# First image in two row tiles, second image moved forward, and another order of loads and stores in the opening of a vision layer

**Profiler page.** How to read it: one execution, slowest core, us unless ns; L and a number is a source line. 1 busy time by engine, 2 the same in 40 slices (tenths; PEclk the granted TensorE clock), 3 DMA queues, 4 the chain that set the end, 5 groups by cost and what they waited for, 6 DMA issues and landing times.

```text
span 1479.1 us, 34197 instructions
## 1 busy us (share of the span) xinstructions
PE 1403.7 (95%) x11780; PEld 1302.3 (88%) x11780; DVE 1146.2 (77%) x2700; ACT 461.3 (31%) x1554; POOL 398.1 (27%) x372
## 2 busy tenths in 40 slices
PE   2799999999999999978999999999999999999996
PEld 1688889888888889978999999999999999999994
DVE  3777787777777777778888878887888788877875
ACT  2256655556555566573200110001100110011000
POOL 1555555555555555542000000000000000000001
PEclk9899999999999999997999999999999999999998
DMA  7644544455555554343100000000000000000000
GB/s 221 153 99 107 122 114 114 115 123 116 123 123 119 119 118 100 75 136 109 37 8 1 7 7 7 0 7 7 7 0 7 7 7 0 7 7 7 7 1 14
DMA packets 88715, 90.99 MB, mean 62 GB/s; under 512 B 13164, under 2 KB 83375, under 8 KB 88671
## 3 DMA queue, kind: packets, MB, share of 16 engines
q1 hardware_dynamic: 72779, 70.17, 19.5%
q10 hardware_dynamic: 13716, 13.73, 3.8%
q0 software_dynamic: 2176, 6.50, 1.5%
HBM read 39.99 MB, written 8.43 MB: 33 GB/s over the span
## 4 chain that ended last, share of the span: by engine, by line
PE 81%; DVE 6%; issue 4%; ACT 4%; DMA 2%; POOL 2%; SPq 1%; ACTq 0%; DVEq 0%; POOLq 0%
PE bank L1551 36%; PE bank L1160 13%; PE bank L1596 12%; PE bank L1236 4%; PE bank L1252 3%; PE bank L1211 3%; ACT prob L800 3%; PE bank L1220 2%; PE bank L1142 2%; DVE masked L967 1%; DVE xn L943 1%; PE bank L1584 1%; PE bank L1569 1%; PE bank L467 1%; DVE x_lo L950 1%
## 5 line engine op out<-in xcount | busy, mean ns | idle before, releaser
L1551 PE MATMUL bank<-me,mx_hi 128*128 128x384 f32 x2048 | 533.3, 342 | 0.0
L1551 PEld LDWEIGHTS bank<-me,mx_hi 128*128 128x128 f32 x2048 | 371.1, 189 | 20.4 <-DVE mx_lo L448 0.3
L1434 DVE SCALAR_TENSOR_TENSOR part<-bank,share,part 128x384 f32<-128x384 f32 x448 | 275.9, 617 | 111.5 <-PE bank L1551 98.0
L1551 PE MATMUL bank<-me,mx_lo 128*128 128x384 f32 x1024 | 345.4, 337 | 0.0
L707 POOL TENSOR_TENSOR rotated<-own_part,other_part 128x512 f32<-128x512 f32 x128 | 162.6, 1293 | 252.9 <-DVE other_part L960 163.2
L1477 DVE SCALAR_TENSOR_TENSOR out_part<-bank,share_n,out_part 128x256 f32<-128x256 f32 x448 | 193.9, 478 | 15.8 <-PE bank L1596 11.3
L800 ACT ACTIVATE prob<-masked,neg_max 128x128 f32<-128x128 f32 x512 | 197.9, 391 | 2.1 <-DVE neg_max L974 2.1
L1551 PEld LDWEIGHTS bank<-me,mx_lo 128*128 128x128 f32 x1024 | 192.8, 188 | 0.0
L1354 POOL TENSOR_TENSOR work<-out_part 128x512 f32<-128x512 f32 x16 | 20.5, 1284 | 592.4 <-DVE out_part L1477 592.4
L1160 PE MATMUL bank<-x_hi,w_hi 128*128 128x256 f32 x512 | 151.8, 297 | 3.2 <-DVE other_part L960 1.7
L712 POOL TENSOR_TENSOR prob<-prob,inv_total 128x512 f32<-128x512 f32 x128 | 139.3, 1099 | 44.4 <-DVE inv_total L980 44.3
(11 more groups left out here) (158 smaller groups left out, 2613.9 us busy)
## 6 DMA issues: line engine op xcount, KB each, us to landing
qk<-rotated SPq DMA_DIRECT2D x512, 64.0 KB, 2.2
x_in<-in_x ACTq DMA_DIRECT2D x16, 768.0 KB, 9.6
stack<-padded SPq DMA_DIRECT2D x39, 288.0 KB
v_cross<-v SPq DMA_DIRECT2D x128, 64.0 KB, 2.0
out<-work POOLq DMA_DIRECT2D x16, 256.0 KB, 2.6
work<-in_w_moe SPq DMA_DIRECT2D x9, 384.0 KB, 4.0
padded<-gray SPq DMA_DIRECT2D x13, 258.0 KB, 2.7
raw<-in_w_moe SPq DMA_DIRECT2D x7, 384.0 KB, 3.4
```

Source lines behind the costliest of these rows:

```text
L1434: nc.vector.scalar_tensor_tensor(out=(qkv if e == EXPERTS - 1 else part)[:, t, :], in0=src, scalar=by, in1=part[:, t, :], op0=ALU.mult, op ...
L1551: last = nc.tensor.matmul(dst, s[:, ct, t * P:(t + 1) * P], w[:, e, ct, :], start=(n == 0), stop=(n == 3 * CT - 1))
```

**Starting point.**

| what | before |
|---|---|
| median of three runs | 1480.23 us (1480.23 to 1481.78) |
| profiled execution | 1480.99 us, span 1479.1 us |
| TensorE busy | 1403.7 us, 95% of the span |
| VectorE busy | 1146.2 us, 77% |
| ScalarE busy | 461.3 us, 31% |
| GpSimd busy | 398.1 us, 27% |
| first projection starts | 32.64 us |
| scores of group 1 (the loop's first work) start | 66.77 us |

**Task.**

```python
gray = jnp.einsum('bchw,c->bhw', x, w)[:, None]
edges = conv(gray, scharr)                       # two filters
h = jnp.sqrt(jnp.square(edges)).sum(axis=1) / 2
h = h + attention(layernorm(h), w_qkv, w_out)    # on rms_norm of its input
h = h + experts(layernorm(h), sim, gates, q_proj, k_proj, v_proj, o_proj)
```

**Modification.** The first image's stack is loaded in two halves of rows (tiles), six transfers instead of three, and each half is filtered, normed, turned and split by itself, in banks of its own. Its gray image is made ahead of the filter bands. ScalarE stores it ahead of the weights. Images 1 and 2 are stored and loaded by sync instead of GpSimd, between weight chunks. The second image's filters come after group 1 of the projection instead of group 2, and its norm and its transposes are earlier (another bank). Chunks 8 to 11 use two slots only, and sync issues them after the moves of group 0 and the third image's stack, ahead of the moves of groups 1 to 3. Their high and low parts are made later.

```diff
+        def slot_of(n):
+
+            return n % RAW_SLOTS if n < CT * GROUPS else RAW_SLOTS - 2 + n % 2
+
+        def raw_loads(n):
+
+            return sum(1 for k in range(n + 1) if slot_of(k) == slot_of(n))
+
         def raw_chunk(n):
 
-            slot = raw_slot[n % RAW_SLOTS]
+            slot = raw_slot[slot_of(n)]
...
+        first_conv_bank = ((bank[0], bank[1]), (o_bank, out_bank))
+        first_turn_bank = (prob_bank, v_bank)
+
+        def first_turned(t):
+
+            return first_turn_bank[t][:, 0:CT * P].rearrange("p (c t) -> p c t", c=CT)
...
+        def load_first_stack(eng):
+
+            eng.wait_ge(*stored_gray(0))
+            for t in range(TT):
+                for dx in range(TAPS):
+                    strips = bass.AP(tensor=padded.tensor, offset=padded.offset + t * P * (COLS + 2) + dx,
+                                     ap=[[COLS + 2, REACH], [STRIP * (COLS + 2), STRIPS], [1, COLS]])
+                    eng.dma_start(stack[REACH * dx:REACH * (dx + 1), t, :, :], strips)\
+                        .then_inc(stack_loaded if t else upper_loaded, 16)
...
             def load_chunk(n):
-                if n >= RAW_SLOTS:
-                    sp.wait_ge(w_hi_ready, n - RAW_SLOTS + 1)
-                    sp.wait_ge(w_lo_ready, n - RAW_SLOTS + 1)
+                if raw_loads(n) > 1:
+                    last = max(k for k in range(n) if slot_of(k) == slot_of(n))
+                    sp.wait_ge(w_hi_ready, last + 1)
+                    sp.wait_ge(w_lo_ready, last + 1)
                 src, slot, _, _ = raw_chunk(n)
-                sp.dma_start(slot, src).then_inc(raw_loaded[n % RAW_SLOTS], 16)
+                sp.dma_start(slot, src).then_inc(raw_loaded[slot_of(n)], 16)
...
             load_chunk(0)
             load_chunk(1)
             sp.dma_start(ident[:, :], identity).then_inc(ident_loaded, 16)
-            for n in range(2, RAW_SLOTS):
+            load_chunk(2)
+            sp.wait_ge(*loaded_stack(0))
+            load_chunk(3)
+            sp.dma_start(rope_t[:, 1, :, :], rope).then_inc(rope_loaded, 16)
+            load_chunk(4)
+            store_gray(sp, 1)
+            load_chunk(5)
+            load_chunk(6)
+            load_stack(sp, 1)
+            load_chunk(7)
+            sp.dma_start(mask_t[:, :, :], mask).then_inc(mask_loaded, 16)
+            store_gray(sp, 2)
+            move_rotated(0, 0)
+            move_values(0, 0)
+            load_stack(sp, 2)
+            for n in range(CT * GROUPS, CHUNKS):
                 load_chunk(n)
-            sp.wait_ge(*loaded_stack(0))
-            sp.dma_start(rope_t[:, 1, :, :], rope).then_inc(rope_loaded, 16)
-            for n in range(RAW_SLOTS, CHUNKS):
-                load_chunk(n)
-            sp.dma_start(mask_t[:, :, :], mask).then_inc(mask_loaded, 16)
-            for g in range(GROUPS):
+            for g in range(1, GROUPS):
                 if g == 2:
                     sp.wait_ge(w_hi_ready, CHUNKS)
                     sp.wait_ge(w_lo_ready, CHUNKS)
...
-            add_edges(0)
-            inverse_root(0)
-            store_gray(pool, 1, first_stored)
-            load_stack(pool, 1, first_loaded)
+            for t, (ready, parts, added, spread_of, rooted) in enumerate((
+                    (upper_abs, 2, upper_h, upper_spread, upper_rstd), (abs_done, 2, h_done, spread_done, rstd_done))):
+                pool.wait_ge(ready, parts)
+                nc.gpsimd.tensor_tensor(h_all[:, t:t + 1, :], abs_e[:, 0, t:t + 1, :], abs_e[:, 1, t:t + 1, :],
+                                        ALU.add).then_inc(added, 1)
+                pool.wait_ge(spread_of, 1)
+                nc.gpsimd.tensor_tensor(rstd[:, t:t + 1], spread[:, t:t + 1], minus_half[:, t:t + 1],
+                                        ALU.pow).then_inc(rooted, 1)
             for g in range(GROUPS):
+                if g == 2:
+                    add_edges(1)
                 rotate(0, g, 0)
+                if g == 2:
+                    inverse_root(1)
                 rotate(0, g, 1)
-                if g == 1:
-                    store_gray(pool, 2, first_stored)
-                    add_edges(1)
-                    inverse_root(1)
-                    load_stack(pool, 2, first_loaded)
             normalise(0, 0)
...
+            def first_edges(t, convolved, taken):
+                act.wait_ge(convolved, 1)
+                nc.scalar.activation(abs_e[:, 0, t, :], first_conv_bank[t][0][:, 0:COLS],
+                                     ACT.Abs).then_inc(taken, 1)
+
+            def first_split(t, turned, taken):
+                act.wait_ge(turned, 1)
+                nc.scalar.activation(x_hi[:, :, t * P:(t + 1) * P], first_turned(t), ACT.Copy).then_inc(taken, 1)
+
+            act.wait_ge(borders_zero, 1)
+            store_gray(act, 0)
             weights_high(0)
             weights_high(1)
-            act.wait_ge(borders_zero, 1)
-            store_gray(act, 0, zero_stored)
+            act.wait_ge(borders_stored, 32)
+            load_first_stack(act)
+            load_image(1)
             weights_high(2)
-            act.wait_ge(borders_stored, 32)
-            load_stack(act, 0, zero_loaded)
+            first_edges(0, upper_conv, upper_abs)
+            first_edges(1, conv_done, abs_done)
+            first_split(0, upper_xt, upper_hi)
+            first_split(1, xt_done, x_hi_done)
+            gray_red(1)
+            load_image(2)
             weights_high(3)
-            weights_high(4)
-            act.wait_ge(*loaded_stack(0))
-            load_image(1)
-            edge_size(0, (0,))
-            gray_red(1)
-            split_x(0)
-            load_image(2)
             act.wait_ge(rope_loaded, 16)
             nc.scalar.activation(rope_t[:, 0, :, :], rope_t[:, 1, :, :], ACT.Copy,
                                  scale=float(HEAD_DIM) ** -0.5).then_inc(rope_scaled, 1)
-            for n in range(RAW_SLOTS, CT * GROUPS):
-                weights_high(n)
+            weights_high(4)
+            weights_high(5)
             values(0, 0)
+            weights_high(6)
             gray_red(2)
+            values(0, 1)
+            edge_size(1, (0, 1))
+            weights_high(7)
+            values(0, 2)
             weights_high(8)
             weights_high(9)
-            values(0, 1)
+            split_x(1, prob_bank)
+            values(0, 3)
             weights_high(10)
             weights_high(11)
-            values(0, 2)
-            edge_size(1, (0, 1))
-            values(0, 3)
-            split_x(1)
             exponent(0, 0)
...
-            def second_edges(f):
-                dve.wait_ge(conv_done, f + 1)
-                nc.vector.tensor_scalar(abs_e[:, 1, :, :].bitcast(U32),
-                                        bank[1][:, :].bitcast(U32).rearrange("p (t c) -> p t c", t=TT),
-                                        0x7FFFFFFF, None, ALU.bitwise_and).then_inc(abs_done, 1)
+            def first_edges(t, convolved, taken):
+                dve.wait_ge(convolved, 1)
+                nc.vector.tensor_scalar(abs_e[:, 1, t, :].bitcast(U32), first_conv_bank[t][1][:, 0:COLS].bitcast(U32),
+                                        0x7FFFFFFF, None, ALU.bitwise_and).then_inc(taken, 1)
+
+            def first_stats(t, added, taken):
+                dve.wait_ge(added, 1)
+                nc.vector.bn_stats(stats[:, t, :], h_all[:, t:t + 1, :]).then_inc(taken, 1)
+
+            def first_moments(t, counted, taken, spread_of):
+                dve.wait_ge(counted, 1)
+                nc.vector.memset(carrier[:, :], 0.0)
+                nc.vector.bn_aggr(moments[:, t, :], stats[:, t, :]).then_inc(taken, 1)
+                dve.wait_ge(taken, 1)
+                nc.vector.tensor_scalar(spread[:, t:t + 1], moments[:, t, 1:2], 1.0 + RMS_EPS, LN_EPS * RMS_EPS,
+                                        ALU.mult, ALU.add).then_inc(spread_of, 1)
+
+            def first_norm(t, rooted, taken):
+                dve.wait_ge(rooted, 1)
+                nc.vector.tensor_scalar(xn[:, t:t + 1, :], h_all[:, t:t + 1, :], moments[:, t, 0:1], rstd[:, t:t + 1],
+                                        ALU.subtract, ALU.mult).then_inc(taken, 1)
+
+            def first_split(t, high, taken):
+                dve.wait_ge(high, 1)
+                ins = nc.vector.tensor_tensor(x_lo[:, :, t * P:(t + 1) * P], first_turned(t),
+                                              x_hi[:, :, t * P:(t + 1) * P].bitcast(F32), ALU.subtract)
+                if taken is not None:
+                    ins.then_inc(taken, 1)
...
+            gray_green(0)
+            gray_blue(0)
             dve.wait_ge(taps_loaded, 32)
...
-            gray_green(0)
-            gray_blue(0)
-            def weights_low(n):
-                dve.wait_ge(w_hi_ready, n + 1)
-                _, slot, hi, lo = raw_chunk(n)
-                nc.vector.tensor_tensor(lo, slot, hi.bitcast(F32), ALU.subtract).then_inc(w_lo_ready, 1)
-
```

(150 more changed lines are left out.)

**Outcome.** The edit hardly moved the run time (+0.49%).

The changed kernel takes 1487.89 us (median of six runs, 1487.55 to 1491.6); the kernel before took 1481.09 us beside it (median of six runs; the first three gave the 1480.23 us above). The ratio is 1.0049, 95% interval 1.0039 to 1.0059: 6.8 us slower. The profiled execution took 1491.6 us (span 1489.9 us), which is 3.7 us over its median, so its total is not set against the kernel before; the order of events in its opening is.

A forecast was written before the change was run, and what follows sets the result against it. The opening, until TensorE enters the image loop, was taken as the bound: 54.5 + 7 + 5.4 + 2.1 opens it near 69 us against 66.77, losing the 6 us early gains and some 2 us more: 1482.5 us, range 1475 to 1488.

The forecast's parts named there:

- The gain in front: Opening: first projection near 26 us instead of 32.6, second image's filters and norm done near 50 us; early gains of 6 us.
- The chain: Before the loop: group 1 moves wait behind chunk 11, which waits for chunk 9's low part; loop opens near 69 us.
- from there to chunk 9's low part: VectorE after chunk 8's low part: two rotations, x_lo, two masks and maxima, chunk 9's low part; about 7 us.
- eight issues: Sync issuing the eight group 1 moves behind chunk 11: 5.2 to 6.1 us, summed as 5.4.
- The first term: Opening, behind the second stack, group 0 moves and third stack: chunk 8's low part ready near 54.5 us.
- The last term: Landing of the group 1 moves, on which the loop waits: 2 to 3 us, summed as 2.1.
- The clock after the opening: Loop entry: TensorE enters out of a long idle stretch at half clock, the same in both kernels.
- The forecast's case for a faster kernel: Opening: undelayed chunk 8, maxima end near 53 us, loop near 61, kernel 1474.5 us; faster by over 0.2% had chance 0.26.

**Why the forecast had the right side and too small a size.**

**Main cause.** The changed kernel is slower (1487.89 against 1481.09 us) because the moves of the second head group (group 1), which the image loop needs first, are issued only after the last weight chunk (chunk 11), and that chunk waits for a slot that VectorE frees only after the first two row maxima, when it makes the low part of chunk 9. With the low part of chunk 9 made right behind that of chunk 8 (0.7 us after it instead of 6.3) and nothing else changed, the kernel took 1480.72 us against 1481.77 us before (ratio 0.9996, 0.9984 to 1.0007): the loss is gone. The loop then opened at 65.20 us. In the changed kernel TensorE stood idle from about 54 to 75.36 us, 21.3 us in one wait, where before the loop opened at 66.77 us. Of the 10.2 us between 75.36 and 65.20 us, 7.0 come from the earlier issue of the moves (1.4 of them from an earlier landing of chunk 8 in that execution); 3.3 come from the landing of the last move, which no longer has the load of the fourth image just ahead of it.

**The gain in front is real and was forecast.** The first projection was put near 26 us; it started at 25.07 us instead of 32.64. The second image's norm was put near 50 us; it was done at 52.1 us. Its x_lo started at 59.82 us (65.99 before), because it stands behind chunk 8 in ScalarE's and VectorE's order. The early gain does not show in the end, as the loop waits for something else.

**The chain was named correctly; its length was not.** The forecast was 1482.5 us, 2 us over the kernel before, from a loop that opens near 69 us: 54.5 for chunk 8's low part, 7 to chunk 9's low part, 5.4 of issues, 2.1 of landing. It opened at 75.36 us. That 1487.89 us still lies under the upper end of the range, 1488, is luck: the terms that missed did so on the same side. The steps that failed are the first and the last term, 4.2 and 3.2 us too small:

| term | forecast | measured |
|---|---|---|
| chunk 8's low part ready | 54.5 us | 58.7 us |
| from there to chunk 9's low part | 7 us | 6.3 us |
| eight issues | 5.4 us | 5.0 us |
| landing of the last move | 2.1 us | 5.3 us |

The first term failed in its inner waits. The forecast had the second stack landed near 38 us and the moves of the first head group (group 0) at once behind it. The stack landed near 39.7 us, and the moves started at 41.58 us: the third gray image, which VectorE finished at 41.13 us, had to be stored first. Behind the third stack's issues the forecast counted 6 us for that stack to land, and then 1.7 us, which is little more than chunk 8's high and low parts take (1.35 us); chunk 8's own transfer had no term. Chunk 8 took 7.56 us, with the third stack of 864 KB ahead of it on the same queue; where no transfer was ahead of it, a chunk of this size took 2.79 us (chunk 11, with the second group's moves ahead of chunks 10 and 11). Sending chunks 8 and 9 ahead of that stack opened the loop at 70.83 us and the kernel took 1486.3 us (1481.77 us before, on the same chip).

The last term took a median landing of 2 to 3 us for one transfer that the loop hangs on. This one had the 768 KB load of the fourth image just ahead of it, on ScalarE's queue. With that load later it landed in 2.01 us, and the kernel took 1486.17 us, against 1489.08 us unaltered on the same chip (1482.03 us before). Both medians are of few runs, so the landing is shown and its price in time only roughly.

**The clock after the opening was called the same in both, and was not.** Granted clock by stretch of the kernel before (stretch, length, PE busy, PEclk, DMA share, GB/s):

```profile
68.00:69.00 1.00, 1.00 (x17) 0.50 0.12 34
69.00:70.00 1.00, 1.00 (x6) 0.55 0.88 301
70.00:71.00 1.00, 1.00 (x11) 1.00 1.09 368
```

and of the changed kernel:

```profile
75.00:76.00 1.00, 0.64 (x12) 0.50 0.74 166
...
80.00:81.00 1.00, 1.00 (x6) 0.50 0.46 114
81.00:82.00 1.00, 1.00 (x9) 0.79 0.34 83
```

0.50 is 1.2 GHz of 2.4 GHz. It lasted some 3 us after the opening before and some 6 us after the change. The first 24 projections took 3.57 us before and 4.87 us here; at full clock the same 24 take 3.05 us. That is 1.3 us more; in a second profile of the changed kernel, of an execution of 1486.47 us, they took 4.08 us, 0.5 us more, so this term varies between executions of one kernel. The length is not tied to how long TensorE had been idle: with chunks 8 and 9 sent early the wait was 15.4 us and the 24 projections took 3.71 us, with chunk 9's low part early the wait was 10.5 us and they took 4.86 us. What sets it stays open.

**Sum.** Opening 8.6 us later plus 1.3 us of clock is 9.9 us, and the group 3 scores do start 9.9 us later (97.47 against 87.59 us). The median lies 6.8 us over before, the profiled execution 10.6 us. In the second profile the loop opens 7.7 us later, the group 3 scores start 8.2 us later, and the execution is 5.5 us longer than the profiled one of before. The loop gives nothing back: GpSimd's last rotations ahead of the changeover to the second phase start at 640.97 us before, and 9.9 and 8.2 us later in the two profiles. The 2.5 us that the second profile wins back lie in the changeover and behind it; why, stays open.

**What would have turned it.** The forecast's case for a faster kernel was that chunk 8 comes without delay, the row maxima end near 53 us, the loop opens near 61 us and the kernel takes 1474.5 us. With chunks 8 and 9 sent early VectorE did not wait for chunk 8 (its low part started at 52.31 us, right behind the second image's norm), yet the row maxima ended at 59.58 us and the loop opened at 70.83 us: VectorE's own work stood ahead of the maxima, and chunk 11 behind them. That case needed a second edit. With chunks 8 and 9 early and the second group's moves ahead of chunks 10 and 11, the loop opened at 58.95 us, but the kernel took 1478.35 us (1481.77 us before, ratio 0.9981, 0.9971 to 0.999): the first exponents and the third group's moves also stand behind the last chunks.

**What to carry to other kernels.**

When loads, stores and moves of one issuing queue are reordered, follow for each critical transfer what the ones ahead of it wait for, down to the slot and the instruction that frees it; here one 0.7 us instruction in the wrong place cost 7 us, the slower landing that came with it included. An engine that runs in program order passes such a wait on to everything behind it, so removing it at the first place (the moves) shows the next (the exponents): remove the wait at its source. A transfer on which a loop start hangs is costed at what it takes beside the loads then in flight, not at the median of its kind.

**What the runs showed of the hardware.**

A 64 KB move on sync's queue took 5.28 and 5.29 us to land (two profiles) when a 768 KB load had been issued on ScalarE's queue 0.9 us ahead of it, 5.46 us in the kernel with chunks 8 and 9 early, where it was the same, and 2.01 us with the load later. Issued 0.57 us behind the move, the load cost it nothing: it landed in 2.03 us. DMA share in the changed kernel near the end of the slow landing (stretch, length, PE busy, PEclk, DMA share, GB/s):

```profile
74.00:75.00 1.00, 0.00 (x0) 0.50 1.13 238
```

The Trainium skill, "DMA: Bandwidth & Descriptors", section "Issuing engines are not separate DMA queues", says that transfers run on the same 16 DMA engines and interleave whichever engine started them. By that, a load on another engine's queue can delay a small move; the trace agrees, 5.29 against 2.01 us.

A 256 KB weight chunk took 7.56 us to land behind 864 KB of stack on the same queue, and 2.79 us with nothing ahead of it.

The granted clock stayed at half for about 3 to 6 us after the loop opened, with no order by the length of the last wait: the first 24 projections took 4.86 us after a wait of 10.5 us, 3.71 us after 15.4 us, and 4.87 and 4.08 us after waits of 21.3 and 21.4 us in two executions of the changed kernel.
